# Attention output projection moved to split half-precision operands normalised before the product, with other hand-over slots around it (8 cores)

## The edit

The mix is no longer copied and turned in single precision. VectorE adds the high and low halves of the mix in PSUM and takes the reciprocal of the row sum; ScalarE writes the normalised mix as a 16-bit high part (twice), VectorE the 16-bit rest. TensorE turns the 96 columns in 16 bits and multiplies them, with two constant rows for the bias, by a 16-bit split Wo. The activation afterwards works in place in PSUM and VectorE adds from there. Wo is scaled and split in the first tiles, its maximum found together with the U weights' maxima, whose reductions are issued at other places in the first tile; the U weights' high and low parts are written later in the second tile. The maximum's turn, its row, the low part of the hidden state and the sum with x take other places in their slots. In the last phase the input products of a step pair are dealt 21 and 15 instead of 17 and 19, and the turn of an output tile goes to the other step of a pair. The diff, without its unchanged lines:

```diff
...
-    HIGH_V_AT, HIGH_U_AT = ((0, 1), (0, 4), (0, 6)), ((1, 1), (1, 2), (1, 4))
-    LOW_V_AT, LOW_U_AT = ((0, 2), (0, 5), (0, 7)), ((1, 2), (1, 4), (1, 6))
+    HIGH_V_AT, HIGH_U_AT = ((0, 1), (0, 4), (0, 6)), ((1, 3), (1, 5), (1, 7))
+    LOW_V_AT, LOW_U_AT = ((0, 2), (0, 5), (0, 7)), ((1, 4), (1, 6), (2, 2))
...
-    WHEN = {'copy_mix': 2, 'turn_mix': 3, 'copy_turned': 4, 'project': 4, 'row_sums': 4, 'attended': 5, 'stats': 6, 'roots': 7, 'norm': 9, 'turn_tokens': 10, 'high': 11, 'low': 10, 'turn_max': 6, 'row': 6, 'added': 5, 'root': 7, 'shifted': 7}
+    WHEN = {'copy_mix': 2, 'turn_mix': 3, 'copy_turned': 4, 'project': 4, 'mix_sum': 1, 'mix_rest': 1, 'attended': 5, 'stats': 6, 'roots': 7, 'norm': 9, 'turn_tokens': 10, 'high': 11, 'low': 10, 'turn_max': 6, 'row': 7, 'added': 5, 'root': 7, 'shifted': 7}
...
-        Wo_x = sb("Wo_x", [2 * VW, C + 1])
+        Wo_raw, Wo_16 = sb("Wo_raw", [QR, C]), sb("Wo_16", [QR, C], h16)
+        out_top, out_pow, out_up, out_by = sb("out_top", [P, 1]), sb("out_pow", [P, 1]), sb("out_up", [P, 1]), sb("out_by", [P, 1])
...
-        peaks, l_peaks = sb("peaks", [P, 6]), sb("l_peaks", [P, 3])
+        peaks, l_peaks = sb("peaks", [P, 6]), sb("l_peaks", [P, 4])
...
-        mix_q, mix_t = sb("mix_q", [P, 2 * VW]), sb("mix_t", [2 * VW, P])
+        mix_q, mix_t = sb("mix_q", [P, 3, D], h16), sb("mix_t", [QR, P], h16)
+        mix_sums = mix_ps[:, 2 * VW:3 * VW]
...
-        attn = sb("attn", [P, C])
...
+        mix_summed, mix_split, out_scaled, out_high = sem("mix_summed"), sem("mix_split"), sem("out_scaled"), sem("out_high")
...
-            return (n - FIRST_OUT,) if n - FIRST_OUT <= newest else (newest,) * (n % PER == 0)
+            return (n - FIRST_OUT,) if n - FIRST_OUT <= newest else (newest,) * (n % PER == 1 and n - FIRST_OUT > newest + 1)
...
         def kept_step(n):
...
-            sp.wait_ge(const_ready, 1)
-            for r in range(2):
-                sp.dma_start(Wo_x[r * VW:r * VW + D, 1:C + 1], Wo).then_inc(wo_loaded, 16)
-            sp.dma_start(Wo_x[D:VW, 1:C + 1], bo.rearrange("(a n) -> a n", a=1)).then_inc(wo_loaded, 16)
+            for r in range(3):
+                sp.dma_start(Wo_raw[r * D:(r + 1) * D, :], Wo).then_inc(wo_loaded, 16)
+            for r in range(QK, QR):
+                sp.dma_start(Wo_raw[r:r + 1, :], bo.rearrange("(a n) -> a n", a=1)).then_inc(wo_loaded, 16)
...
             def store(n, o):
...
-            pool.memset(Wo_x[:, :], 0.0).then_inc(const_ready, 1)
+            pool.memset(mix_t[QK:QR, :], ONE).then_inc(const_ready, 1)
...
+            pool.memset(l_peaks[:, :], 0.0)
...
-                    if (u, c) == (0, 3):
+                    if (u, c) == (0, 5):
...
-                dve.wait_ge(const_ready, 1)
-                V.tensor_copy(Wo_x[D:VW, 0:1], qkv_by[D:VW, 2:3]).then_inc(wo_ready, 1)
...
-            def scale_out_bias():
-                dve.wait_ge(wo_loaded, 3 * 16)
-                V.tensor_scalar(Wo_x[D:VW, 1:C + 1], Wo_x[D:VW, 1:C + 1], qkv_by[D:VW, 2:3], None, ALU.mult).then_inc(wo_ready, 1)
+            bias_and_low = slice(2 * D, QK + 1)
...
+            def out_peaks():
+                dve.wait_ge(wo_loaded, 5 * 16)
+                dve.wait_ge(ident_ready, 4)
+                link(V.tensor_scalar(Wo_raw[QK:QR, :], Wo_raw[QK:QR, :], qkv_by[QK:QR, 2:3], 1.0 / ONE, ALU.mult, ALU.mult))
+                V.tensor_reduce(l_peaks[bias_and_low, 3:4], Wo_raw[bias_and_low, :], AX.X, ALU.max, apply_absolute_value=True)
...
+            def out_factors():
+                link(V.tensor_scalar(out_pow[:, :].bitcast(i32), out_top[:, :].bitcast(i32), 0x7F800000, None, ALU.bitwise_and))
+                link(V.reciprocal(out_up[:, :], out_pow[:, :]))
+                V.tensor_scalar(out_by[:, :], out_pow[:, :], pow2[:, 3:4], 2.0 ** -23, ALU.mult, ALU.mult)
+                V.tensor_scalar(out_up[:, :], out_up[:, :], 2.0 ** 12, None, ALU.mult).then_inc(out_scaled, 1)
...
+            def out_low():
+                dve.wait_ge(out_high, 1)
+                V.scalar_tensor_tensor(Wo_16[bias_and_low, :], Wo_raw[bias_and_low, :], out_up[bias_and_low, :], Wo_16[bias_and_low, :],
+                                       ALU.mult, ALU.subtract).then_inc(wo_ready, 1)
...
             def spans():
...
+                link(V.tensor_scalar(out_top[:, :], misc[:, 2 * P + 3:2 * P + 4], 1e-30, None, ALU.max))
...
             def recurrence_setup(u, c):
...
-                    state_peaks(0)
-                    state_peaks(1)
-                if (u, c) == (0, 1):
...
-                if (u, c) == (0, 3):
-                    spread_tops(misc, 3, 2)
+                if (u, c) == (0, 4):
+                    spread_tops(misc, 4, 2)
+                if (u, c) == (0, 5):
...
-                    scale_out_bias()
-                if (u, c) == (0, 6):
+                if (u, c) == (0, 7):
...
+                if (u, c) == (0, 7):
+                    out_factors()
+                if (u, c) == (1, 1):
+                    out_low()
...
+                if t == GROUPS + 1:
+                    out_peaks()
...
+                    state_peaks(0)
...
-                    store_queries(t)
...
-            def row_sums(a):
-                dve.wait_ge(projected, a + 1)
-                V.reciprocal(rsum[:, :], token_bank(a)[:, 0:1]).then_inc(rsum_ready, 1)
+                if c == 0:
+                    state_peaks(1)
...
+            def mix_sum(a):
+                dve.wait_ge(mixed_chunk, CHUNKS * (a + 1))
+                V.tensor_reduce(mix_sums, mix_ps[:, 0:2 * VW].rearrange("p (r v) -> p v r", r=2), AX.X, ALU.add).then_inc(mix_summed, 1)
+                dve.wait_ge(mix_summed, a + 1)
+                V.reciprocal(rsum[:, :], mix_sums[:, D:VW]).then_inc(rsum_ready, 1)
...
+            def mix_rest(a):
+                dve.wait_ge(rsum_ready, a + 1)
+                dve.wait_ge(mix_split, a + 1)
+                V.scalar_tensor_tensor(mix_q[:, 1, :], mix_sums[:, 0:D], rsum[:, :], mix_q[:, 0, :], ALU.mult, ALU.subtract).then_inc(mix_copied, 1)
...
             def attended_added(a):
...
-                V.tensor_tensor(x_all[:, a, :], attn[:, :], x_all[:, a, :], ALU.add).then_inc(t_ready, 1)
+                V.tensor_tensor(x_all[:, a, :], token_bank(a)[:, 0:C], x_all[:, a, :], ALU.add).then_inc(t_ready, 1)
...
             def slot(u, c):
...
+                added = token_at("added", u, c)
+                if added:
+                    for n in step_at("hidden_lo", u, c):
+                        kept_low(n)
+                for a in added:
+                    attended_added(a)
...
-                for a in token_at("row_sums", u, c):
-                    row_sums(a)
-                for a in token_at("added", u, c):
-                    attended_added(a)
-                for n in step_at("hidden_lo", u, c):
-                    kept_low(n)
+                for a in token_at("mix_sum", u, c):
+                    mix_sum(a)
+                if not added:
+                    for n in step_at("hidden_lo", u, c):
+                        kept_low(n)
+                for a in token_at("mix_rest", u, c):
+                    mix_rest(a)
...
+            mix_sum(TILES - 1)
...
+            mix_rest(TILES - 1)
...
-                    if n == KEPT:
-                        row_sums(TILES - 1)
...
-                if g >= COPIED:
+                if COPIED <= g < GROUPS - 1:
...
             def copy_mix(a):
-                act.wait_ge(mixed_chunk, CHUNKS * (a + 1))
-                A.activation(mix_q[:, :], mix_ps[:, 0:2 * VW], ACT.Copy).then_inc(mix_copied, 1)
+                act.wait_ge(rsum_ready, a + 1)
+                wait(act, mix_turned, a)
+                A.activation(mix_q[:, 0::2, :], mix_sums[:, 0:D].unsqueeze(1).broadcast_to((P, 2, D)), ACT.Copy, scale=rsum[:, :]).then_inc(mix_split, 1)
...
+            def out_weights():
+                act.wait_ge(out_scaled, 1)
+                A.activation(Wo_16[:, :], Wo_raw[:, :], ACT.Copy, scale=out_up[0:QR, :]).then_inc(out_high, 1)
...
             def copy_turned(a):
...
-                A.activation(mix_t[:, :], token_bank(a)[0:2 * VW, 0:P], ACT.Copy).then_inc(mix_ready, 1)
+                A.activation(mix_t[0:QK, :], token_bank(a)[:, :].bitcast(h16)[0:QK, 0:P], ACT.Copy).then_inc(mix_ready, 1)
...
             def attended_scaled(a):
-                act.wait_ge(rsum_ready, a + 1)
-                wait(act, t_ready, a)
-                A.activation(attn[:, :], token_bank(a)[:, 1:C + 1], ACT.Relu, scale=rsum[:, :]).then_inc(attended, 1)
+                act.wait_ge(projected, a + 1)
+                A.activation(token_bank(a)[:, 0:C], token_bank(a)[:, 0:C], ACT.Relu, scale=out_by[:, :]).then_inc(attended, 1)
...
             def token_norm(a):
...
+                if (u, c) == (1, 0):
+                    out_weights()
...
             def turn_max(u):
...
+                if u == 1:
+                    pe.wait_ge(span_ready, 1)
...
```

(28 more changed lines are left out.)

## The computation

```python
q = relu(LN(x) @ Wq + bq); k = relu(LN(x) @ Wk + bk); v = relu(LN(x) @ Wv + bv)   # 32 channels each
attn = softmax(q @ k.T)                     # 4096 x 4096
out = relu((attn @ v) @ Wo + bo)            # back to 256 channels
x = x + out                                 # tokens
t = LN(x)                                   # input of a recurrence, hidden size 256
# per time step: i, o = sigmoid(t @ U + h @ V + b); g = tanh(t @ U_c + h @ V_c + b_c)
# c = h * c + i * g;  h = o * tanh(c)
y = x + h
```

## Baseline

| | before |
|---|---|
| median of 3 runs | 539.32 us (538.9 to 551.7) |
| profiled execution | 538.65 us, span 536.8 us on the slowest core |
| PE, DVE, ACT, POOL busy over the span | 93%, 84%, 66%, 64% |
| busy in 200 to 300 us: PE, DVE, ACT, POOL | 100.00, 91.42, 74.46, 89.01 us |
| busy in 300 to 400 us: PE, DVE, ACT, POOL | 99.78, 88.86, 75.75, 90.64 us |
| mix copies of tiles, first and last of nine in that window | 206.8 and 290.2 us |
| granted TensorE clock, 74 to 86 us | 0.72 of full, 1.00 around it |

### Its profile

The page is one execution under the profiler, slowest core; times in us unless marked ns, Lnnn a source line. Parts: engine busy times, 40 slices in busy tenths (PEclk is TensorE's granted clock), DMA queues, the critical chain, the costliest instruction groups (busy, mean ns, idle before and its releaser), DMA issues.

```text
span 536.8 us, 26774 instructions; the slowest of 8 cores (535.2 to 536.8 us)
## 1 busy us (share of the span) xinstructions
PE 498.7 (93%) x11086; PEld 441.1 (82%) x11086; DVE 449.6 (84%) x1693; ACT 356.9 (66%) x971; POOL 340.9 (64%) x409
## 2 busy tenths in 40 slices
PE   1789877999999999999999999999998999999993
PEld 1656445798888989889898988989897999999992
DVE  2798788799899899989989998999965888777775
ACT  0799368677777777777777777777774455555552
POOL 4375789989989988998998899899891000000000
PEclk9999979999999999999999999999999999999998
DMA  5930000000000000000000000000000221111111
GB/s 120 219 107 2 2 1 1 3 4 3 4 3 4 4 4 4 4 4 4 4 4 4 2 5 3 4 5 2 4 5 2 52 57 42 30 33 33 34 32 32
DMA packets 11919, 11.89 MB, mean 22 GB/s; under 512 B 2000, under 2 KB 11796, under 8 KB 11796
## 3 DMA queue, kind: packets, MB, share of 16 engines
q1 hardware_dynamic: 11358, 10.07, 7.8%
q10 hardware_dynamic: 438, 0.08, 0.1%
HBM read 5.95 MB, written 4.19 MB: 19 GB/s over the span
## 4 chain that ended last, share of the span: by engine, by line
PE 82%; DVE 6%; ACT 5%; issue 3%; DMA 1%; POOL 1%; ACTq 0%; DVEq 0%; POOLq 0%
PE bank L1296 11%; PE bank L1281 11%; PE bank L1202 10%; PE bank L1274 10%; PE bank L1189 10%; PE bank L1350 7%; PE bank L1213 6%; PE bank L1221 4%; PE bank L1378 3%; PE bank L1240 3%; PE bank L1128 2%; PE bank L1395 1%; PE bank L1249 1%; DMA bv_all<-in_L_conv_bv_dram 1%; ACT g_n L962 1%
## 5 line engine op out<-in xcount | busy, mean ns | idle before, releaser
L426 POOL TENSOR_TENSOR probs_lo<-probs 128x512 f16<-128x512 f32 x256 | 263.2, 1055 | 26.1 <-ACT probs L991 14.6
L564 DVE TENSOR_REDUCE chunk_max<-bank 128x1 f32<-128x512 f32 x256 | 173.8, 681 | 5.8 <-PE bank L1189 5.0
L991 ACT ACTIVATE probs<-bank 128x512 f32<-128x512 f32 x256 | 151.6, 594 | 7.1 <-PE bank L1202 6.1
L1189 PE MATMUL bank<-keys,queries 128*128 128x512 f16 x256 | 98.0, 384 | 2.5 <-DVE chunk_max L564 2.3
L1202 PE MATMUL bank<-queries,keys 128*128 128x128 f16 x1024 | 99.2, 219 | 1.0 <-ACT queries L985 0.8
L1296 PE MATMUL bank<-l_hi,U_hi 128*128 128x64 f16 x696 | 79.2, 193 | 0.0
L1296 PE MATMUL bank<-l_hi,U_lo 128*128 128x64 f16 x696 | 79.2, 193 | 0.0
L1296 PE MATMUL bank<-l_lo,U_hi 128*128 128x64 f16 x696 | 79.1, 193 | 0.0
L1296 PEld LDWEIGHTS bank<-l_lo,U_hi 128*128 128x128 f16 x696 | 62.6, 98 | 19.9
L1213 PE MATMUL bank<-vals,probs 128*128 128x66 f16 x1024 | 75.0, 195 | 2.3 <-ACT mix_q L995 2.3
L1221 PE MATMUL bank<-vals,probs_lo 128*128 128x33 f16 x1024 | 65.1, 178 | 0.0
(11 more groups left out here) (224 smaller groups left out, 1445.4 us busy)
## 6 DMA issues: line engine op xcount, KB each, us to landing
x_all<-in_x_dram SPq DMA_DIRECT2D x16, 256.0 KB, 7.0
out_dram<-y_out SPq DMA_DIRECT2D x64, 64.0 KB, 2.1
V_raw<-in_L_ffn_V_i_dram SPq DMA_DIRECT2D x1, 256.0 KB
U_raw<-in_L_ffn_U_i_dram SPq DMA_DIRECT2D x1, 256.0 KB
V_raw<-in_L_ffn_V_c_dram SPq DMA_DIRECT2D x1, 256.0 KB
U_raw<-in_L_ffn_U_c_dram SPq DMA_DIRECT2D x1, 256.0 KB
V_raw<-in_L_ffn_V_o_dram SPq DMA_DIRECT2D x1, 256.0 KB
U_raw<-in_L_ffn_U_o_dram SPq DMA_DIRECT2D x1, 256.0 KB
```

The source lines that it names most:

```text
L426: pool.tensor_tensor(probs_lo[:, k % PARTS, :], probs[:, k % FULL, :], probs_top[:, k % FULL, :], ALU.subtract).then_inc(low_done, 1)
L564: V.tensor_reduce(chunk_max[:, c:c + 1], peak_bank(u, c)[:, :], AX.X, ALU.max).then_inc(peak_read, 1)
L991: A.activation(probs[:, k % FULL, :], score_ps[k % 2][:, :], ACT.Exp, bias=LN_SHIFT, scale=score_scale).then_inc(exp_done, 1)
L1189: E.matmul(peak_bank(u, c)[:, :], queries[:, u * P:(u + 1) * P], keys[:, c * CH:(c + 1) * CH], start=True, stop=True).then_inc(peak_scored, 1)
```

## Measured

The edit cost 2.1% of the run time.

The changed kernel took 550.38 us (549.33 to 551.55), the kernel before in the same comparison 545.51 us; the ratio is 1.0214, interval 1.0142 to 1.0287. That ratio compares unlike executions: all six of the changed kernel had at least one pair of neighbouring cores with a lower granted clock that ran some 13 us longer, a slow pair (the sixth took 580.47 us, with four cores of one die at a lower clock), while it is held against the two of the kernel before that were free of this, 538.9 and 539.32 us, and not against its other two, 551.7 and 581.29 us. In a second comparison, on a chip where the executions compared were free of such pairs, the changed kernel took 538.15 us against 539.55 us: ratio 0.9969, interval 0.9959 to 0.9978. So the change by itself saves 0.3%.

The account below looks back on a forecast made before the run. TensorE was taken to bound the kernel from about 105 to 402 us, and the recurrence behind it too. From 539.3 us, 10 us for the tiles and 1 us for the start gave 528.5, rounded to 528.8 us, range 523.5 to 535.

Parts of the forecast that it names:

- 0.42 us of TensorE saved in each of about 29 tiles: Mix turn 0.12 to 0.05 us and projection 0.46 to 0.11 us on TensorE, at most 12 us, all on the path.
- 0.3 to 0.4 us survive: Part of each tile's TensorE saving expected to remain despite VectorE's load and hand-overs with little slack: 9 to 11 us.
- 1 us won at the start: First tiles, bound by GpSimd: waits for the mix copy and the maxima go away in part, counted as 1 us.
- nothing in the last phase: Re-dealt last phase: same work, TensorE or the step's chain of dependent operations stays full, so 0 us.
- VectorE's work fits: In each tile VectorE has some 9.7 us of work in 10.0 us, GpSimd over 9; hand-overs have a few tenths slack.
- the forecast's own 0.35 us: Two small operations more on VectorE in each tile, about 0.35 us by its shortest rows of 0.15 to 0.2 us.
- idle time of 0.68 us a tile ahead of the tokens' low part: VectorE's wait in each tile, just where the new sum and rest are issued, so they fill idle time.
- waits that go away: At the start, 2.1 us for the mix copy behind the U copies and 1.8 us for the maxima, gone in part.
- The rival named: In every tile reduce, reciprocal, ScalarE, rest miss TensorE's slot, holding it 0.5 us or more: 543 us; no separate chance given.

## Review

### Why the prediction was wrong

The forecast was 528.8 us, in a range of 523.5 to 535: 0.42 us of TensorE saved in each of about 29 tiles, of which 0.3 to 0.4 us survive (9 to 11 us), 1 us won at the start, nothing in the last phase. (These terms add up to 528.3 us, not to the 528.5 us that it gave ahead of rounding.) Measured was 550.38 us against 545.51 us, ratio 1.0214; where no core had a lower clock it was 538.15 us against 539.55 us, so that 1.4 us were saved and not 10.5.

**The measured slowdown is not the change's.** It is made by pairs of neighbouring cores whose granted clock was 0.81 from 28 to 186 us: there such a core needs 11.40 us a tile where one at full clock needs 10.27 us, and ends at 547.5 us instead of 532 to 536 us. In the first comparison all six executions of the changed kernel had such a pair, and the ratio was taken against two of the kernel before that had none. Four things speak against the change as its cause. The other two executions of the kernel before in that comparison took 551.7 and 581.29 us, as long as the changed kernel's at the lower clock. The clock falls at 24 to 28 us, ahead of all but preparations of what was changed. In a second comparison the same kernel took 538.15 us against 539.55 us (ratio 0.9969, interval 0.9959 to 0.9978), nine of ten executions without such a pair. In a third, on another chip than the second, the kernel before had 550.8 to 552.9 us in 12 of 17 executions, and two kernels with the new projection, one with the old last phase and one with the old start as well, had cores at the lower clock in 16 of 22. What lowers the clock on one chip and not on another stays open, and so does whether the changed kernel as a whole meets it a little more often: six of six against two of four is too few to tell. The trace of one undisturbed execution, from which the forecast was made, does not show it.

**What the change itself does is small, and there the step that failed is that VectorE's work fits: "some 9.7 us of work in a tile of 10.0 us", so that 0.3 to 0.4 us a tile survive.** The saving is real: turn and projection hold TensorE for 0.18 us instead of 0.58. But the tile went from 10.42 to 10.27 us only, 0.15 us. By busy share times period VectorE had 9.53 us before (91.42% of 10.42), and with the forecast's own 0.35 us that makes 9.88 us, not 9.7: 99% of a tile of 10.0 us. Measured are 9.91 us in 10.27 us, 96.6%, with about 0.35 us left as gaps between dependent small operations. So the term was mis-sized, and nothing was set aside for gaps that stay. The main cause of the missing gain is VectorE's load, and an experiment shows it. With VectorE's row-maximum reductions cut from 512 to 384 columns in the changed kernel, all hand-overs kept, the tile took 10.03 us and the kernel 529.51 us; the same cut in the kernel before left 10.42 us and 538.08 us (one execution each, and the reductions themselves end sooner as well). So TensorE's own time in a tile was forecast well, and with VectorE out of the way the kernel lies within 1 us of the forecast.

**The idle time of 0.68 us a tile ahead of the tokens' low part was read rightly and counted once too often.** The new operations do fill it (19.0 us of waiting between 110 and 400 us became 0.5). But VectorE had 0.89 us idle in a tile in all. The new work takes 0.38 us of it and the shorter tile was to take 0.42 us, which leaves 0.09 us, less than the 0.35 us of gaps that VectorE could not close.

**Late tiles were not looked at.** From the time step at which the kept state is also written out, VectorE has one or two operations of 0.28 us more in a tile, and once a copy of the state of 0.95 us. Before, TensorE hid most of this (10.6 us once, then 10.42); now it lengthens the tile (11.36 us once, then 10.49). The five last intervals of the loop cost 0.9 us more than before. The copy took 0.46 us before, and the rows show what sets its length, first before the change and then with it (core 7):

```profile
352.63 0.46 DVE L780 COPY warm_c<-two_c 128x128 f32<-128x128 f32 x1
351.97 1.04 POOL L426 TENSOR_TENSOR probs_lo<-probs 128x512 f16<-128x512 f32 x1
347.51 0.95 DVE L808 COPY warm_c<-two_c 128x128 f32<-128x128 f32 x1
347.35 1.04 POOL L429 TENSOR_TENSOR probs_lo<-probs 128x512 f16<-128x512 f32 x1
```

Each time it ends 0.08 us behind the GpSimd operation that was under way when it began. It does so on all 64 cores of the eight traces, with lengths from 0.46 to 1.02 us. That it waits for GpSimd is read from this; no run takes the GpSimd operation away.

**The start was called 1 us faster: the first tile is, and the next three lose more than that.** The first mix copy comes 1.0 us earlier than before (82.2 us against 83.1), although it comes 0.5 us later in its slot. From there to the fourth it takes 31.1 us against 28.8, so the fourth comes at 113.3 us against 112.0. The forecast counted waits that go away, of 2.1 us for the mix copy and 1.8 us for the maxima; the second is gone, of the first 1.0 us is left, and new ones came (on core 0, the wait for the row of maxima grew from 1.0 to 1.7 us and that for the queries from 0.8 to 2.1 us). It did not count the preparation that the split projection brings: a maximum, factors and a low part of its weights. Part of the loss goes with the clock. In the changed kernel the granted clock falls to 0.50 once more behind 82 us on most cores, in the kernel before on none of the eight. Core 0 and core 5 of the changed kernel in the second comparison; the granted clock is the third number from the end:

```profile
82.00:96.00 14.00, 9.72 (x163) 7.21 (x162) 12.78 (x35) 12.44 (x26) 13.81 (x17) 1.00 0.01 1
82.00:96.00 14.00, 9.80 (x137) 7.18 (x138) 12.32 (x30) 11.53 (x25) 12.61 (x15) 0.88 0.01 1
```

The four undisturbed cores of the changed kernel without such a second fall take 30.1 to 30.2 us from the first mix copy to the fourth, the ten with one 30.6 to 32.1 us. What lowers the clock there was not isolated. With the first tiles scheduled as before the kernel took 539.6 us instead of 538.15 us and its fourth mix copy came at 115.3 us. The re-deal is thus worth 1.5 us, and what it repays was brought in by the same change.

**The last phase was called neutral and costs 0.8 us.** From the last mix copy to the end, cores at full clock take 136.0 us with the new deal and 135.2 us with the old. Where each step of a pair turns an output, 21 input products behind a turn make a step of 2.50 us. The other step, with 15, does not fall below 2.28 us, since part of its input products waits 0.12 us until ScalarE has read what they overwrite: 4.78 us a pair against 4.65. The amount of work is the same, as forecast; a pair's time is not.

**The rival named, a missed hand-over of 0.5 us in every tile (543 us), did not occur in that size.** Waits of TensorE for the mix's rest that show as idle time are 1.7 us in all between 110 and 400 us, in three waits; ahead of the turn of the mix it loses a further 0.07 us in each tile, as one of several results of VectorE that come late.

### What to carry to other kernels

Before crediting a saving on the engine that bounds a loop, compute what it leaves for the next engine: busy share times period, plus the new work, against the new period. Here 9.53 + 0.35 = 9.88 us in a tile of 10.0 us was to be had beforehand, 99%, and this engine reached 96.6% when it became the bound. How much of the period the gaps take was only known afterwards; at 91.4% VectorE had not yet held TensorE up. Where an engine becomes the bound, one-off and late-phase operations on it that were free begin to count. Judge a difference of one per cent by the cores at full clock, by several chips and by all executions of both kernels, since one pair of cores at 0.81 of the clock moved the slowest core by 13 us.

### What the runs showed of the hardware

A granted clock of 0.81 appeared on pairs of neighbouring cores (4 and 5; in another execution 4 to 7), beginning at 24 to 28 us and ending at 184 to 190 us while TensorE was still fully busy, and not on the other cores of the program. One chip showed such cores in none of 21 executions of the kernel before, another in 12 of 17. On the first of these all eight cores of the profiled execution had 1.00 between 110 and 170 us with TensorE busy for all of the time.

A copy of 128 float32 columns on VectorE took 0.46 to 1.02 us, always ending 0.08 us behind the GpSimd operation under way, where other VectorE operations on 128 columns in the same stretch took 0.28 to 0.29 us, with GpSimd busy for about 90% of the time.
